# Dense tails of a graph network as one software pipeline, with tower-wise products and batches of four blocks

## The chip, the core and the metric

The kernel runs on one core of one Trainium2 chip. A core has TensorE (PE, matrix products and transposes into PSUM), VectorE (DVE), ScalarE (ACT), GpSimd (POOL, here almost only the issuer of indirect DMAs) and SyncE (SP, the issuer of plain DMAs), each with its own instruction stream, joined by semaphores. The metric is the device time of one execution in microseconds. Everything is fp32.

## The reference

`x` is 3125 x 128. There are 53,125 edges, sorted by target, each node with a self loop. A first layer is a normalised sum over neighbours, then two layers of aggregation with four towers of 32 features:

```
h = relu(layernorm(x)); x = x + relu((h + 2 * segsum(norm * h[src], dst)) @ W.T + b)
y = relu(layernorm(x))
for l in range(2):
    h = layernorm(y) * g1 + c1
    m = tower_product(concat(h[dst], h[src]), W_pre) + b_pre
    aggs = concat(mean(m), min(m), max(m), std(m))            # over the edges of a node
    comb = concat(h, aggs, aggs * amp, aggs * att)            # per tower, 13 x 32 wide
    y = y + (tower_product(comb, W_post) + b_post) @ W_lin + b_lin
    y = y + gelu((layernorm(y) * g2 + c2) @ W1 + b1) @ W2 + b2
out = x + y
```

`amp` and `att` are one number per node each, made from its degree.

## The kernel before

Nodes lie in 25 blocks of 128 rows (NB = 25, P = 128, D = 128). The work is three phases q = 0, 1, 2. Each has an edge scan and, behind it, a dense tail over the blocks.

The edge scan (L421 to L425 on POOL, L580 to L582 on ScalarE, L939 to L953 on VectorE, L390 on SP) gathers the table rows of 416 edge columns, lifts them into PSUM, runs a segmented scan for min, max, sum and sum of squares on VectorE, and stores every running state to `states[q]`. Then one row per partition is mended (L433 to L437), and POOL gathers the last state of each node, one indirect DMA per block, into `nst` (L445). The scan's code is the same before and after.

The dense tails are written as passes over all 25 blocks with `over_blocks`: a list of stages, each with a lag in blocks, the first five blocks written out, the rest in a loop of five blocks per turn. Each engine runs the stages of its part in that order. Between passes the statistics of all 25 blocks have to be complete: `norm_scalars` (L838 to L848) makes mean and variance of 25 columns at once, ScalarE takes the root (L463), VectorE the reciprocal.

Tail 0 has a first pass (`first_rows`, `times_w`, `first_bias`, `first_x`), a relu pass on ScalarE with statistics on VectorE, and the table pass of layer 0. Tail 1 has the aggregate pass and the MLP pass of layer 0 and the table pass of layer 1. Tail 2 has the aggregate pass and the MLP pass of layer 1 and one store of the whole output.

- Aggregate pass, per block: VectorE makes mean, min and max plus the node's own part and the variance (L1055, L1059, L1065), ScalarE the square and the root (L589, L594), TensorE four transposes (L685) and four products of 384 columns with `wagg`, in which W_post and W_lin are folded together (L728), and VectorE adds the three 128-column parts times 1, amp and att (L1070, L1074, L1078) and takes statistics (L817).
- MLP pass, per block: VectorE normalises (L1023), TensorE transposes, ScalarE copies with g2 and c2 (L549), TensorE makes four products with W1 (L742), ScalarE gelu (L607), TensorE four products with W2 (L751), VectorE adds bias and residual (L1091, L1096, L1101).
- Table pass, per block: normalise, transpose, copy, one product of 128 and one of 256 columns (L712, L714), `own` by ScalarE (L566), `bout` and `acc` by VectorE (L1035 to L1042), and a store of `bout` into the next table by SP (L381). POOL begins the next scan when all 25 stores have landed.

## Time and profile before

| | us |
|---|---|
| median of 3 runs | 2111.75 (2111.36 to 2112.68) |
| the profiled execution | 2109.26 |
| its span | 2107.4 |
| POOL busy | 1264.3 (60%) |
| VectorE busy | 1121.8 (53%) |
| ScalarE busy | 570.9 (27%) |
| TensorE busy | 387.5 (18%) |

The shares are means over stages with quite different limits: in the scans POOL and VectorE work and TensorE idles, in the tails it is the other way round. An entry of TensorE in the profile is a half of an fp32 product (two entries for each) or one whole transpose; `PEld` are its weight loads, which run beside. A row of VectorE shows an instruction from its start to the end of its writes, so the next one starts some 0.08 us before the shown end. PEclk in a view by windows is the granted clock of TensorE: 1.00 is 2.4 GHz, 0.50 is 1.2 GHz, and a stretch's number is the mean over its time.

### The profile page before, as it was taken

How to read it: one execution, taken by the hardware profiler on the slowest of the kernel's cores; microseconds unless marked ns; L12 is line 12 of the kernel's file. 1: busy time of each engine (PE TensorE's matmuls, PEld its weight loads, DVE VectorE, ACT ScalarE, POOL GpSimd, SP SyncE). 2: the span in 40 equal slices, each digit the busy share in tenths (PEclk: the TensorE clock that was granted, in tenths of full speed). 3: DMA queues.
4: the chain of work that ended last, by engine and by line, in shares of the span. 5: the costliest groups of instructions: out<-in, count | busy, mean ns of one | idle time of the engine just before them, and what ended most of it. 6: DMA issues, size and time to landing. Idle time of an engine off the chain costs nothing.

```text
span 2107.4 us, 19406 instructions
## 1 busy us (share of the span) xinstructions
PE 387.5 (18%) x1957; PEld 275.8 (13%) x1957; DVE 1121.8 (53%) x3250; ACT 570.9 (27%) x1285; POOL 1264.3 (60%) x1340
## 2 busy tenths in 40 slices
PE   2400000000045000000000088840000000000888
PEld 1300000000023000000000045830000000000557
DVE  6222222222265666666666565556666666665654
ACT  4200000000034333333333233643333333332335
POOL 1777777777642777777777431027777777774200
PEclk8555555555557555555555599975555555555999
DMA  4433333333311676767676531027676767675201
GB/s 111 106 102 107 102 107 102 107 102 107 95 34 62 254 269 255 263 260 266 257 270 256 218 94 31 0 75 265 252 269 256 269 257 267 260 264 211 85 25 32
DMA packets 154517, 354.39 MB, mean 168 GB/s; under 512 B 34336, under 2 KB 102944, under 8 KB 127856
## 3 DMA queue, kind: packets, MB, share of 16 engines
q1 hardware_dynamic: 105760, 255.75, 31.0%
q0 software_dynamic: 45120, 97.80, 17.3%
q10 hardware_dynamic: 3600, 0.47, 0.3%
q14 instruction: 29, 0.24, 0.0%
q8 instruction: 8, 0.13, 0.0%
HBM read 101.39 MB, written 252.51 MB: 168 GB/s over the span
## 4 chain that ended last, share of the span: by engine, by line
POOL 43%; issue 18%; DMA 14%; PE 12%; ACT 8%; DVE 5%; DVEq 1%; ACTq 0%; SPq 0%; POOLq 0%
POOL rows L425 42%; DMA rows<-table,src_i 12%; PE ps L728 4%; PE ps L742 2%; PE ps L751 2%; ACT ps L582 2%; ACT ps L580 2%; ACT ps L581 2%; PE ps L685 1%; POOL rows L445 1%; PE ps L714 1%; PE ps L712 1%; DVE state L945 1%; DVE state L1055 0%; ACT state L607 0%
## 5 line engine op out<-in xcount | busy, mean ns | idle before, releaser
L425 POOL DMA_INDIRECT rows<-table,src_i x1248 | 1180.4, 946 | 595.5 <-issue 341.9
L939 DVE SCALAR_TENSOR_TENSOR state<-state,lim,ps 128x256 f32<-128x256 f32 x832 | 395.4, 475 | 388.5 <-ACT ps L582 388.5
L945 DVE SCALAR_TENSOR_TENSOR state<-state,keep,ps 128x256 f32<-128x256 f32 x832 | 394.2, 474 | 0.0
L953 DVE SCALAR_TENSOR_TENSOR state<-state,keep,rows 128x128 f32<-128x128 f32 x416 | 147.0, 353 | 365.7 <-DMA rows<-table,src_i 323.5
L580 ACT ACTIVATE ps<-rows 128x512 f32<-128x512 f32 x208 | 125.0, 601 | 712.5 <-DMA rows<-table,src_i 588.7
L671 PE MATMUL ps<-ident,state 128*128 128x128 f32 x9 | 2.7, 438 | 1545.8 <-DVE state L945 1060.5
L671 PEld LDWEIGHTS ps<-ident,state 128*128 128x128 f32 x9 | 1.6, 213 | 1546.9 <-DVE state L945 1061.3
L546 ACT COPY turned<-ps 128x512 f32<-128x512 f32 (+1 forms) x75 | 34.9, 466 | 524.9 <-PE ps L685 524.9
L728 PE MATMUL ps<-wagg,turned 128*128 128x384 f32 x400 | 141.3, 498 | 8.3 <-DVE cur L1078 8.3
L445 POOL DMA_INDIRECT rows<-states,end_i x75 | 71.1, 948 | 114.3 <-DVE var L1065 99.0
L582 ACT ACTIVATE ps<-rows 128x512 f32<-128x512 f32 x208 | 123.2, 592 | 0.0
L581 ACT COPY ps<-rows 128x512 f32<-128x512 f32 x208 | 118.8, 571 | 0.0
L728 PEld LDWEIGHTS ps<-wagg,turned 128*128 128x128 f32 x400 | 73.4, 193 | 53.2 <-DVE cur L1078 10.2
L607 ACT ACTIVATE state<-ps,b1c 128x128 f32<-128x128 f32 x200 | 57.0, 368 | 25.2 <-PE ps L742 25.2
L742 PE MATMUL ps<-turned,w 128*128 128x128 f32 x400 | 56.7, 287 | 3.4 <-ACT state L607 2.8
L751 PE MATMUL ps<-w,state 128*128 128x128 f32 x400 | 53.6, 278 | 0.7 <-ACT state L607 0.7
L742 PEld LDWEIGHTS ps<-turned,w 128*128 128x128 f32 x400 | 51.3, 201 | 5.7 <-issue 2.4
L594 ACT ACTIVATE state<-var,epsc 128x128 f32<-128x128 f32 x50 | 20.1, 401 | 114.8 <-DVE var L1065 114.8
L751 PEld LDWEIGHTS ps<-w,state 128*128 128x128 f32 x400 | 49.4, 195 | 1.1 <-ACT state L607 1.1
L1070 DVE SCALAR_TENSOR_TENSOR part<-ps,amp,acc 128x128 f32<-128x128 f32 x50 | 17.5, 351 | 51.4 <-PE ps L728 51.3
L1091 DVE TENSOR_TENSOR part<-ps,b2row 128x128 f32<-128x128 f32 x50 | 14.6, 291 | 52.8 <-PE ps L751 52.8
L685 PE MATMUL ps<-ident,state 128*128 128x128 f32 x200 | 33.4, 292 | 39.3 <-ACT state L594 34.8
(160 smaller groups left out, 779.4 us busy)
## 6 DMA issues: line engine op xcount, KB each, us to landing
states<-state SPq DMA_DIRECT2D x208, 1024.0 KB, 4.2
states<-state SPq DMA_DIRECT2D x104, 256.0 KB, 2.2
rows<-table,src_i POOLq DMA_INDIRECT x1248, 2.6
table<-bout SPq DMA_DIRECT2D x50, 64.0 KB, 1.5
table<-own SPq DMA_DIRECT2D x5, 320.0 KB, 4.6
out<-acc SPq DMA_DIRECT2D x1, 1600.0 KB, 7.1
rows<-states,end_i POOLq DMA_INDIRECT x75, 3.3
w<-in_L_gnn_W SPq DMA_DIRECT2D x1, 512.0 KB, 4.1
```

Source lines behind the costliest of these rows:

```text
L425: pool.indirect_dma_start(rows[:, n % RING, j], None, table[q], bass.IndirectOffsetOnAxis(ap=src_i[:, k:k + 1], axis=0)).then_inc(gathered ...
L445: pool.indirect_dma_start(nst[:, n % U, 0:w], None, states[q], bass.IndirectOffsetOnAxis(ap=end_i[:, n:n + 1], axis=0)).then_inc(nst_in[n ...
L580: nc.scalar.mul(lift[g % 2][:, 0], rows[:, g], -1.0)
L581: nc.scalar.copy(lift[g % 2][:, 1], rows[:, g])
L582: nc.scalar.square(lift[g % 2][:, 2], rows[:, g]).then_inc(lifted, 1)
L607: last = nc.scalar.activation(hid[:, j, c * P:(c + 1) * P], ps_m[j % 2][:, c * P:(c + 1) * P], ACT.Gelu, bias=b1c[:, l, c:c + 1])
L728: last = nc.tensor.matmul(ps_m[j % 2][:, 0:3 * D], turned[:, j, c * D:(c + 1) * D], wagg[:, l, c], start=(c == 0), stop=(c == 3))
L742: last = nc.tensor.matmul(ps_m[j % 2][:, c * P:(c + 1) * P], w1[:, l, c * P:(c + 1) * P], turned[:, j, 0:D], start=True, stop=True)
L751: last = nc.tensor.matmul(ps_o[j % 2][:, 0:D], hid[:, j, c * P:(c + 1) * P], w2[:, l, c], start=(c == 0), stop=(c == DM // P - 1))
L939: nc.vector.scalar_tensor_tensor(out=state[:, g, j, 0:2 * D].rearrange("p (a f) -> p a f", a=2), in0=state[:, pg, pj, 0:2 * D].rearrange(" ...
L945: nc.vector.scalar_tensor_tensor(out=state[:, g, j, 2 * D:4 * D].rearrange("p (a f) -> p a f", a=2), in0=state[:, pg, pj, 2 * D:4 * D].rea ...
L953: nc.vector.scalar_tensor_tensor(out=state[:, g, j, 2 * D:3 * D], in0=state[:, pg, pj, 2 * D:3 * D], scalar=keep[:, bass.ds(k, 1)], in1=ro ...
```

## The change

The scans stay. All three tails are written anew, without loops and without passes that wait for each other.

- Blocks go in batches of four (`BATCHES`, the last has one block). VectorE's elementwise operations on states, residuals and biases take 512 columns at once. Statistics, roots and scalars are made per batch.
- Aggregate products go by tower: `agg` holds, for a block and a tower, the 32 features of mean, min, max and std side by side, one transpose per tower, and one product of 96 columns with `wt` per tower. The products with W_lin are no longer folded in: the sum of the three parts (`scaled` on ScalarE, `merged` and `tower` on VectorE) is transposed once more and multiplied by W_lin, together with the product of h and a folded `whl`.
- Tail 0 is one pipeline of 33 steps, in which the first pass, the relu, the statistics and the table pass of layer 0 follow one another with lags of 0 to 8 steps.
- Tails 1 and 2 have 30 steps over blocks, in which the aggregate pass runs and, in the last ones, the first batch's W1 products. Then comes a loop over seven batches for the MLP. In tail 1 the table pass of layer 1 stands inside that loop, one batch behind.
- Where gelu has begun on ScalarE, the root is made on VectorE by three Newton steps (`refined`), on the last two batches of the aggregate pass and on all of the table pass in tail 1.
- The ring of gathered node states has eight places in place of five, the output is stored by batch, b_lin (and b2 for the last layer) is added to the residual ahead of the scan, nodes without edges read a row of zeros.

The core of the diff, from the new file:

```diff
-                    for c in range(4):
-                        last = nc.tensor.matmul(ps_m[j % 2][:, 0:3 * D],
-                                                turned[:, j, c * D:(c + 1) * D], wagg[:, l, c],
-                                                start=(c == 0), stop=(c == 3))
+                        for t in range(TOWERS):
+                            last = nc.tensor.matmul(ps_m[n % 2][:, t * 3 * FIN:(t + 1) * 3 * FIN],
+                                                    turned[:, n % 3, t * P:(t + 1) * P], wt[:, l, t],
+                                                    start=True, stop=True)
...
+        ring_m = [ps_c]
...
+            def table_mm(l, b, ring):
+                n = BATCHES[b][0]
+                pe.wait_ge(t_copy, l * NQ + b + 1)
+                for i in range(pairs_before(b), pairs_before(b + 1)):
+                    _, j, m = PAIRS[i]
+                    if i >= len(ring):
+                        pe.wait_ge(t_own, l * len(PAIRS) + i - len(ring) + 1)
+                        pe.wait_ge(t_out, l * len(PAIRS) + i - len(ring) + 1)
...
+                for b in range(NQ):
+                    if b + 1 < NQ:
+                        mlp_turn(b + 1)
+                        for c in range(DM // P):
+                            times_w1(b + 1, c)
+                    times_w2(b)
+                    if l + 1 < LAYERS and b >= 1:
+                        table_turn(l + 1, b - 1)
+                        table_mm(l + 1, b - 1, ring_m)
...
+                for b, (n, m) in enumerate(BATCHES):
+                    dve.wait_ge(m_w2, l * NQ + b + 1)
+                    got = ps_o[b % 2][:, 0:m * D].rearrange("p (j f) -> p j f", f=D)
+                    if l + 1 < LAYERS:
+                        after(nc.vector.tensor_tensor(many(cur, n, m), got, many(cur, n, m),
+                                                      ALU.add))
...
+                        moments("table", n, m)
+                        refined("table", n, m, (l + 1) * NQ + b + 1)
+                        table_z(l + 1, b)
...
+                    if b + 2 < NQ:
+                        mlp_z(b + 2)
+                    if l + 1 < LAYERS and b >= 1:
+                        table_out(l + 1, b - 1, ring_m)
```

`mark` and `after` put a wait of VectorE on its own operation. `mlp_z` and `table_z` normalise a batch, `mlp_turn` and `table_turn` transpose it, `table_own` is ScalarE's masked copy and `table_out` VectorE's add of b_pre into `bout`.

TensorE in the MLP stage of tail 1 (`state` holds gelu's result, `zt` and `acc` the turned rows, `m_x` is the residual's semaphore, `t_out` and `t_own` free the one PSUM bank of the table products). Before, one block:

```order
L685 MATMUL ps<-ident,znorm 128x128 [waits turned_a,z_v]
L739 REGISTER_ALU
L742 MATMUL ps<-turned,w 128x128 [waits hid_a,turned_a]
L742 MATMUL ps<-turned,w 128x128 x3
L749 REGISTER_ALU [waits hid_a]
L751 MATMUL ps<-w,state 128x128 [waits xa_v]
L751 MATMUL ps<-w,state 128x128 x3
```

Now, one batch of four blocks and the start of the next:

```order
L811 MATMUL ps<-zt,w 128x512 [waits m_hid,m_copy] x4
L822 MATMUL ps<-w,state 128x128 [waits m_x,m_hid]
L822 MATMUL ps<-w,state 128x128 x15
L750 MATMUL ps<-ident,tnorm 128x128 [waits t_z,t_copy]
L750 MATMUL ps<-ident,tnorm 128x128 [waits t_z] x3
L763 MATMUL ps<-wab,acc 128x256 [waits t_out,t_own,t_copy]
L763 MATMUL ps<-wab,acc 128x256
L763 MATMUL ps<-wab,acc 128x256 [waits t_out,t_own]
L763 MATMUL ps<-wab,acc 128x256
L801 MATMUL ps<-ident,znorm 128x128 [waits m_z,m_copy]
```

The table's transposes and products, a pass of their own before, stand between the W2 products of a batch and the next transposes of the MLP, and wait twice for the bank.

VectorE in the same stage. Before, in the MLP pass of the last layer, one block:

```order
L1091 TENSOR_TENSOR part<-ps,b2row 128x128 [waits out_pe]
L1095 REGISTER_ALU
L1096 ISA [waits xa_v]
L1096 TENSOR_TENSOR cur<-part,cur 128x128
L1100 REGISTER_ALU
L1101 ISA [waits x_v]
L1101 TENSOR_TENSOR acc<-cur,xin 128x128
L1023 ISA [waits turned_pe,norm_v]
L1023 REGISTER_ALU
L1023 TENSOR_SCALAR znorm<-cur,rstd,nmr 128x128
```

Now, the end of one batch in tail 1 and the start of the next, behind the moments and the first two Newton steps:

```order
L973 TENSOR_TENSOR slope<-guess 128x4 [waits prep]
L974 SCALAR_TENSOR_TENSOR slope<-slope,plus 128x4 [waits prep]
L977 SCALAR_TENSOR_TENSOR rstd_table<-slope,guess 128x4 [waits prep]
L951 SCALAR_TENSOR_TENSOR nmr_table<-mean_table,rstd_table 128x4 [waits prep]
L1125 TENSOR_SCALAR tnorm<-cur,rstd_table,nmr_table 128x128 [waits t_turn,norm_table]
L1125 TENSOR_SCALAR tnorm<-cur,rstd_table,nmr_table 128x128 [waits t_turn] x3
L1235 TENSOR_SCALAR znorm<-cur,rstd_mlp,nmr_mlp 128x128 [waits m_turn,norm_mlp]
L1235 TENSOR_SCALAR znorm<-cur,rstd_mlp,nmr_mlp 128x128 x3
L1136 TENSOR_TENSOR bout<-ps,bprerow 128x256 [waits t_own,t_st1]
L1136 TENSOR_TENSOR bout<-ps,bprerow 128x256 [waits t_own]
L1288 TENSOR_TENSOR cur<-ps,cur 128x512 [waits m_w2]
L1290 TENSOR_TENSOR cur<-cur,b2row 128x512 [waits prep]
```

The normalisation for the MLP (L1235) and the table's last add (L1136) stand behind the statistics and Newton steps of the batch whose W2 products have just been added.

VectorE in the aggregate pass. Before, one block (two more L1055, for mean and min, stand ahead of it):

```order
L1055 SCALAR_TENSOR_TENSOR state<-rows,has,own 128x128
L1058 REGISTER_ALU
L1059 SCALAR_TENSOR_TENSOR var<-rows,inv,msq 128x128 [waits sq_a]
L1065 TENSOR_SCALAR var<-var 128x128 [waits var_v]
L1069 REGISTER_ALU
L1070 ISA [waits mm_pe]
L1070 SCALAR_TENSOR_TENSOR part<-ps,amp,acc 128x128
L1074 REGISTER_ALU [waits xa_v]
L1074 SCALAR_TENSOR_TENSOR part<-ps,att,part 128x128
L1078 REGISTER_ALU [waits xb_v]
L1078 TENSOR_TENSOR cur<-ps,part 128x128
```

Now, one step of the four of a batch:

```order
L1246 SCALAR_TENSOR_TENSOR merged<-ps,att,scaled 128x128 [waits s_amp]
L1254 TENSOR_TENSOR cur<-ps,cur 128x128 [waits s_lin]
L1261 TENSOR_TENSOR tower<-ps,merged 128x128 [waits s_ot,s_att]
L1216 TENSOR_TENSOR state<-own,raw 128x16x32 [waits mean_v]
L1223 TENSOR_TENSOR var<-sq,msq 128x512 [waits nst_v,std_a,sq_a]
L1226 TENSOR_SCALAR var<-var 128x512 [waits prep]
L982 BN_STATS bn_mlp<-cur 128x6 [waits s_x]
```

The seven or eight 128-wide operations of a block have become four 128-wide ones in each step and 512-wide ones in three steps of four.

## Rows read from the trace of the kernel before

**Rows 1.** Chain that ended last, in time: start us, us, what; hand-overs of the tails

```profile
583.66 0.97 POOL rows L445
...
667.68 1.53 DMA table<-bout
...
1210.23 0.97 POOL rows L445
...
1211.51 0.95 POOL rows L445
...
1401.74 1.53 DMA table<-bout
...
1943.87 0.96 POOL rows L445
```

**Rows 2.** Windows by stage: us, busy PE, PEld, DVE, ACT, POOL, PEclk, DMA, GB/s

```profile
634.30:669.20 34.90, 26.94 (x125) 18.33 (x125) 24.02 (x100) 18.87 (x50) 0.00 (x0) 0.91 0.16 48
...
1210.23:1308.90 98.67, 82.54 (x300) 48.26 (x300) 61.80 (x225) 29.66 (x75) 23.74 (x25) 0.95 0.23 67
...
1311.40:1364.70 53.30, 50.87 (x425) 49.35 (x425) 25.14 (x94) 40.09 (x127) 0.00 (x0) 0.97 0.00 0
1364.70:1403.30 38.60, 27.57 (x125) 18.57 (x125) 26.11 (x114) 19.29 (x51) 0.00 (x0) 0.91 0.14 43
```

**Rows 3.** Timeline of VectorE at tail 1's aggregate pass end: start us, us, engine, operation

```profile
1308.01 0.35 DVE L1074 SCALAR_TENSOR_TENSOR part<-ps,att,part 128x128 f32<-128x128 f32 x1
1308.39 0.29 DVE L1078 TENSOR_TENSOR cur<-ps,part 128x128 f32<-128x128 f32 x1
1308.60 0.48 DVE L817 BATCH_NORM_STATS2 bn<-cur 128x6 f32<-128x128 f32 x2
...
1309.35 0.20 DVE L831 TENSOR_TENSOR vsum<-bn 128x25 f32<-128x25 f32 x1
1309.58 0.18 DVE L832 TENSOR_SCALAR mean<-mean 128x25 f32<-128x25 f32 x1
...
1311.02 1.12 DVE L1023 TENSOR_SCALAR znorm<-cur,rstd,nmr 128x128 f32<-128x128 f32 x4
```

**Rows 4.** Groups by line, VectorE: busy us, mean ns, idle before; widest tensor_tensor from SBUF

```profile
L895 DVE TENSOR_TENSOR keep<-dst_f 128x415 f32<-128x415 f32 x1 | 0.6, 591 | 0.0
```

**Rows 5.** Timeline of TensorE in the aggregate pass of tail 1

```profile
1243.85 0.65 PE L685 MATMUL ps<-ident,state 128*128 128x128 f32 x4 [0.52 <-ACT state L594]
1244.40 2.84 PE L728 MATMUL ps<-wagg,turned 128*128 128x384 f32 x8
```

**Rows 6.** Timeline of TensorE in the MLP pass of tail 1

```profile
1338.06 1.06 PE L751 MATMUL ps<-w,state 128*128 128x128 f32 x8
1338.95 0.27 PE L685 MATMUL ps<-ident,znorm 128*128 128x128 f32 x1
```

**Rows 7.** Groups by line and shape, ScalarE

```profile
L546 ACT COPY turned<-ps 128x512 f32<-128x512 f32 x50 | 28.3, 566 | 3.0 <-PE ps L685 3.0
L549 ACT ACTIVATE turned<-ps,c2c,g2c 128x128 f32<-128x128 f32 x50 | 23.4, 472 | 3.2 <-PE ps L685 3.2
...
L566 ACT ACTIVATE own<-ps,has 128x128 f32 (+1 forms) x50 | 18.3, 367 | 22.7 <-PE ps L714 22.0
```

**Rows 8.** Timeline of tail 1: first VectorE operation, first transposes of the MLP pass

```profile
1213.56 0.35 DVE L1055 SCALAR_TENSOR_TENSOR state<-rows,inv,own 128x128 f32<-128x128 f32 x1 [6.62 <-DMA rows<-states,end_i]
...
1311.43 0.58 PE L685 MATMUL ps<-ident,znorm 128*128 128x128 f32 x2 [3.84 <-DVE znorm L1023]
```

**Rows 9.** Windows at the start of both MLP passes, columns as in rows 2

```profile
1314.00:1316.00 2.00, 2.00 (x11) 2.00 (x11) 0.00 (x0) 1.67 (x7) 0.00 (x0) 0.50 0.00 0
...
2046.00:2050.00 4.00, 3.71 (x18) 3.70 (x18) 0.00 (x0) 3.37 (x8) 0.00 (x0) 0.50 0.01 2
```

**Rows 10.** Timeline of SP's queue: the first table's stores

```profile
39.61 3.98 SPq L372 DMA_DIRECT2D table<-own  x5
```

**Rows 11.** Timeline of VectorE: start of the last edge scan

```profile
1412.33 0.48 DVE L939 SCALAR_TENSOR_TENSOR state<-state,lim,ps 128x256 f32<-128x256 f32 x1 [10.17 <-ACT ps L582]
```

More of the change, by code:

```diff
@@ L225, in graph_layers @@
         blank = sem("blank")
+        none_in = sem("none_in")
         dst_in = sem("dst_in")
@@ L858, in _, with row_stats @@
+            def row_stats(kind, source, n):
+                return nc.vector.bn_stats(bn[kind][:, 6 * n:6 * n + 6], blk(source, n))
+            dve.wait_ge(x_in, 16)
+            for n in range(NB):
+                last = row_stats("lead", xin, n)
+            after(last)
+            moments("lead", 0, NB)
+            rooted("lead", 0, NB, 1)
             for t, n in enumerate(SEEN_V):
```

1008 lines of the change are left out of this document (604 added, 404 removed).

## The prediction

> **What bounds the kernel now.** I read the chain that ended last first. It hands over at five places [rows 1]: the last node-state gather phase begins at 583.66, 1210.23 and 1943.87 us, and the tables are stored by 669.21 (667.68 + 1.53) and 1403.27. Between a table and the next 1210.23 or 1943.87 lies an edge scan, whose code is the same in both kernels. So the span of 2107.4 is three dense tails, 85.6 (tail 0), 193.0 (tail 1) and 163.5 us (tail 2), together 442.1, and 1665.3 us that the change leaves alone. The busy time by stage comes next [rows 2]: in the aggregate pass TensorE works 82.5 of 98.7 us and VectorE 61.8; in the MLP pass TensorE 50.9 of 53.3; in the table pass nobody is full (27.6, 26.1 and 19.3 of 38.6). Tail 0's first pass follows the gathers, one per 1.25 to 1.28 us [rows 1]. Last I took the prices of single instructions. The reader is to see in the first view where the scans end and how much of the span the change can touch at all, and in the second which engine would be next once TensorE is relieved.
>
> **Prices.** VectorE, start to start [rows 3]: 0.21 us for a 128-wide tensor_tensor, 0.38 for a scaled one that the next waits for, 0.27 for one block's normalisation (four in 1.12), and 0.23 for a tiny operation that waits for its predecessor. The 415-wide tensor_tensor shows 0.59 against 0.29 at 128 [rows 3, 4], 1.05 ns per element, so 512 wide shows 0.69, or 0.61 start to start. Its bounds are 0.51 (the 415-wide one's own, 0.59 less the same overlap of 0.08) and 0.84 (four of 128); I take 0.61, since the slope is between two measured widths. TensorE at full clock [rows 5]: four 384-column products 2.8, two entries for each, and four transposes 0.55; a 128-column product 0.22 (eight entries in 0.89) [rows 6]. A 96-column product is in no row; it lies between 0.17 (by columns) and 0.22 (no gain under 128). ScalarE [rows 7]: 0.47 with scale and bias, 0.37 for the masked copy, and 0.6 for 512 columns, 0.75 with a scale and a bias.
>
> **Aggregate pass.** Before, TensorE bounds it: four transposes and four 384-column products, 3.4 to 3.6 us per block. Now it has four transposes 0.5, four 96-column products 0.67 to 0.89, a transpose 0.11 and two 128-column products 0.44, together 1.7 to 1.95. That removes the bound, and VectorE is next: per block three operations on PSUM and one of statistics, 0.9 with the wait between merged and tower; per batch six 512-wide operations 3.7, a clamp with its wait 0.45, moments (three dependent steps of six operations, and the wait for the statistics) 1.05 and the root's reciprocal and shift 0.5. A batch is 4 x 0.9 + 5.7 = 9.3, or **2.3 us per block**. ScalarE (0.45 + 0.37 + 0.6 + shares, 1.6) stays below. The start gets longer: the first VectorE operation is at 1213.56 [rows 8], block 0 takes 1.9 us to its root, then three blocks wait for the fourth gather (1217.4) and pass as one group of 3.2 us, then the next four for the eighth gather (1222.4), at half clock. I reckon step 8 at 1238.8. Three batches of 9.3 give 1266.7, the last four steps with their small group 7.5, and 2.8 to the first MLP transposes: 1277.0, where the kernel before has 1311.4. The first batch's W1 products sit in four steps (5.6), then the second batch's transposes and copy (1.7), its W1 (3.4) and the first W2 (3.6): **W2 of batch 0 ends at 1291.3**. The Newton roots of the last two batches (12 dependent tiny operations, 2.7 each) lie beside that.
>
> **MLP pass with the table pass inside (tail 1).** The order shows that this doesn't overlap. mlp_z(b+2) stands on VectorE behind everything that waits for W2 of batch b, and TensorE's W1(b+2) needs it; and ring_m has one bank, so the second pair of table products of batch b-1 waits for table_out, which comes still later. So the batch is a circle. VectorE's leg: two adds of 512 at 0.73, statistics 0.85, moments 0.95, Newton 12 x 0.22 + 0.2 = 2.85, two normalisations of four blocks 1.1 each, first table_out 0.4, hand-overs 0.2: 8.9. TensorE's leg at full clock: pair 0.86, transposes with ScalarE's masked copies and mlp_copy behind them 1.6, W1 4 x 0.85 = 3.4, W2 16 x 0.22 = 3.6: 9.5. In VectorE's leg TensorE has some 2.3 us of table work and then stands for over 6 us. The stand of 3.84 us before the MLP pass [rows 8] was followed by half clock (0.50 at 1314 and at 2046) for 3 to 5 us, which costs half of that [rows 9]; I add 2.0. **20.4 us per batch**. From 1291.3: 18.7 (no table yet), 3 x 20.4, 16.5 (the last batch has one block), 10.2, and 10.3 for the drain of two tables: 1408.2, stored 1409.8. Tail 1 is 199.6, **6.6 longer**: 34 us won in the aggregate pass are given back.
>
> **Tail 2.** The same circle without tables. VectorE: two dependent adds 1.46 and a normalisation 1.1, 2.6; hand-over and the last transpose 0.2; mlp_copy 0.85; W1 3.4, W2 3.6: 10.6, against 8.1 for four blocks now (53.3 / 25 x 4 = 8.5 with its start). The stand is 3.4 us; I take two thirds of the clock's price, 1.3 (bounds 0 and 2.4): 11.9. From 1291.3 + 733.6 = 2024.9: 4 x 11.9, 7.9, 0.9, and 2.7 for the last add and a store of one block in place of the whole output: 2084.0. Tail 2 is 140.1, **23.4 shorter**.
>
> Of the chip's clock: each burst began at the low level after both stands that the trace has. The Trainium skill (TensorE: Matmul & The Clock Gate, section "HAM oscillation — how this bites in real kernels") says that bursts of products separated by waits begin throttled every time. By that rule tail 2 would pay 2.0 in each batch and not 1.3, and the time would be 2084.
>
> **Tail 0.** Now one pipeline of 25 + 8 steps, no longer three passes. VectorE per batch: 4 x (0.26 + 0.26 + 0.21 + 0.1), two moments 2.1, two roots 1.1, normalisation 1.1, four statistics 0.9, two table_outs 0.8: 9.3. That is more than the gathers' 4 x 1.25, so VectorE becomes the bound. First operation 586.1, the first eight steps mostly at the gathers' pace to 597.6, four batches of 9.2 to 634.4, the drain of eight steps 19.6, the store 1.5: 655.5. **13.7 shorter**. At half clock TensorE's 9.1 per batch with the bias product would be about level; it then works without pause, as in the table pass, where the clock rose [rows 2].
>
> **Beside other work, at nothing.** Eight more weight loads and three stores of a zero row stand on SP ahead of the first table store, which waits for its blocks until 39.61 [rows 10]; SP would be late only if these eleven took over 15 us. Adding b_lin and b2 ahead of the scan, 3.9 us (tail 0) and 7.7 (tail 1), sits where VectorE idles 10.17 us for the first gathers [rows 11]; uncovered it would cost 3.9 and 7.7. ScalarE's function tables change as often as before. Gathers have a ring of eight and run ahead.
>
> **Sum.** -13.7 + 6.6 - 23.4 = -30.5; span 2076.9. The profiled run took 2109.26 for 2107.4, 1.9 outside the span, and the median of the runs is 2.5 above it: 2111.75 - 30.5 = **2081**. Two ways of counting (0.61 or 0.66 per wide operation, 0.2 or 0.23 per tiny one) move it to 2068 and 2096.
>
> **Rivals.**
> 1. *Batches cheaper than I count, clock kept* (no 2.0 and 1.3: -10 and -6; tiny operations on four columns at 0.18: -4): **2061**. For it: the tiny rows are 25 wide. Chance 0.18.
> 2. *The table pass really hides*: a batch costs TensorE 0.5 + 3.4 + 3.6 + 0.5 + 1.7 and hand-over, 10.5, so tail 1 loses 48: **2033**. Against it stands the order on both engines. 0.04.
> 3. *VectorE dearer in the wide operations* (0.84 each, short runs of 32 elements in the aggregates, or 0.3 lost per step between engines): 0.35 per block in two passes, 0.2 in tail 0, 50 x 0.35 + 25 x 0.2 = +22: **2103**. 0.14.
> 4. *Slower: half clock through all batches.* TensorE's legs of 8 to 9.5 us are cut by stands of 3 to 8; if the clock doesn't come back within one, each batch pays 8.3 in tail 1 and not 2.0, and 7.4 in tail 2 and not 1.3: 5 x 6.3 + 5 x 6.1 = 62, **2143**. It decides from 3 us more per batch on. For it: TensorE stands in between; against: the MLP pass as a whole has 50.9 of 53.3 us busy and ran at 0.97 [rows 2], so the clock was back soon after its start. 0.08.
> 5. Several of 3 and 4 in part cancel the gain, within 0.2%: 0.04.
>
> **Numbers.** Forecast 2081 has 0.52 (its own range 2068 to 2096). A measurement of this kernel can tell about 0.2% (4 us) from no change. Faster: 0.52 + 0.18 + 0.04 + 0.13 (rival 3 but for its last 0.01) = 0.87; same 0.04; slower 0.08 + 0.01 = 0.09. The range 2053 to 2110 leaves out rivals 2 and 4 and a little of each side.
>
> **What would show it.** In the profile after: W2 of the first batch ends 81 us after tail 1's first gather; then TensorE stands over 6 us in each batch with m_z or t_out as releaser, batches 20 us apart in tail 1 and 12 in tail 2; VectorE is over 85% busy in the aggregate pass and TensorE at 0.9 clock or more. Wrong would be: aggregate pass above 2.7 us per block, table products that don't wait, or a clock of 0.5 all through.

## The result, and the profile after

| | before | forecast | after |
|---|---|---|---|
| time, us | 2111.56 | 2081 (2053 to 2110) | **2132.84** (2130.58 to 2136.68, 4 runs) |
| tail 0 | 85.6 | 71.9 | 90.3 |
| tail 1 | 193.0 | 199.6 | 218.8 |
| tail 2 | 163.5 | 140.1 | 160.2 |

The changed kernel takes 1.0106 of the time of the kernel before (95% interval 1.0094 to 1.0119; 2111.56 is that kernel's median in the same session). It is slower by 1.1%, where 30 us less was forecast. The profiled execution took 2133.0 us, with a span of 2131.2.

The hand-overs, as in [rows 1]. First GpSimd's timeline (start us, us, engine, operation), then the chain that ended last:

```profile
580.26 0.97 POOL L489 DMA_INDIRECT rows<-states,end_i  x1 [1.54 <-DMA states<-fixed,fix_i]
...
1211.35 0.97 POOL L489 DMA_INDIRECT rows<-states,end_i  x1 [2.01 <-DMA states<-fixed,fix_i]
...
1971.03 0.96 POOL L489 DMA_INDIRECT rows<-states,end_i  x1 [2.02 <-DMA states<-fixed,fix_i]
```

```profile
668.57 1.99 DMA table<-bout
...
1428.66 1.53 DMA table<-bout
```

Each tail runs from its first gather to its table's landing (670.56, 1430.19) or to the end of the span. They give 90.3, 218.8 and 160.2 us. The scans are what they were (540.8 us each between a table and the next gather; 541.0 and 540.6 before). Tail 0 begins 3.4 us earlier, and each tail ends 18 to 20 us later, counted from its own beginning, than the forecast had it: 18.4 + 19.2 + 20.1 - 3.4 = 54.3, which is the measured span (2131.2) less the forecast one (2076.9).

The windows by stage, as in [rows 2]: tail 0's steady part; tail 1's aggregate pass; two batches of MLP and table pass in tail 1; two MLP batches in tail 2:

```profile
606.80:652.10 45.30, 39.09 (x122) 27.32 (x121) 29.06 (x149) 19.88 (x59) 5.66 (x6) 0.61 0.13 34
1211.35:1294.10 82.75, 61.63 (x408) 55.97 (x409) 52.26 (x180) 38.09 (x91) 25.05 (x25) 0.80 0.28 80
1310.80:1328.90 18.10, 9.96 (x46) 6.75 (x47) 7.23 (x33) 3.52 (x5) 0.00 (x0) 0.72 0.00 0
1348.40:1369.60 21.20, 13.50 (x58) 8.94 (x57) 7.96 (x35) 5.55 (x10) 0.00 (x0) 0.76 0.05 13
2068.90:2079.90 11.00, 8.28 (x44) 5.72 (x44) 2.41 (x6) 3.52 (x5) 0.00 (x0) 1.00 0.09 25
2079.90:2092.60 12.70, 9.98 (x44) 6.31 (x44) 2.41 (x6) 3.52 (x5) 0.00 (x0) 0.87 0.07 21
```

In the aggregate pass no engine is full: VectorE works 52.3 of 82.8 us, TensorE 61.6, ScalarE 38.1. In three steady batches of it (1246.30 to 1282.20) VectorE works 26.1 of 35.9 us and TensorE 27.0, at a granted clock of 0.95. That is the shape of a kernel whose engines wait for each other in turn. The timeline of the aggregate pass (all engines, some rows left out) shows at which instruction:

```profile
1266.43 0.43 DVE L1226 TENSOR_SCALAR var<-var 128x512 f32<-128x512 f32 x1
...
1266.89 0.72 ACT L622 ACTIVATE state<-var,epsc 128x512 f32<-128x512 f32 x1 [2.09 <-DVE var L1226]
1267.51 0.35 ACT L655 ACTIVATE tower_t<-ps,bpostc 128x128 f32<-128x128 f32 x1
1267.76 0.36 ACT L663 ACTIVATE scaled<-ps,amp 128x128 f32<-128x128 f32 x1
1268.01 0.58 ACT L670 COPY turned<-ps 128x512 f32<-128x512 f32 x1
1268.15 0.35 DVE L1246 SCALAR_TENSOR_TENSOR merged<-ps,att,scaled 128x128 f32<-128x128 f32 x1 [1.10 <-ACT scaled L663]
...
1268.65 1.13 PE L851 MATMUL ps<-wt,turned 128*128 128x96 f32 x8 [1.67 <-ACT turned L670]
```

ScalarE's root of a batch's variances (L622) stands for 2.09 us for VectorE's clamp, which is the last thing VectorE does for the aggregates in a step. Behind that root, in ScalarE's own queue, are the three operations that everyone needs for the next step: the copy of the towers, the scaled part and the copy of the turned aggregates. So VectorE then stands 1.10 us for `scaled`, and TensorE 1.67 for `turned`. Grouped by who waits for whom, for 44 us of the pass (total us, times, longest):

```profile
DVE merged L1246 <- ACT scaled L663: 11.7, 12, 1.1
PE ps L851 <- ACT turned L670: 9.7, 7, 1.7
ACT state L622 <- DVE var L1226: 8.1, 4, 2.1
ACT scaled L663 <- PE ps L851: 7.5, 8, 1.0
```

In tail 2's MLP pass TensorE's timeline has both halves of the forecast circle, the stand for the normalisation and the low clock behind it (eight entries of W1 in 5.40 us, 3.70 at full clock in the batch before):

```profile
2070.73 1.01 PE L801 MATMUL ps<-ident,znorm 128*128 128x128 f32 x4 [1.86 <-DVE znorm L1235]
2072.61 3.70 PE L811 MATMUL ps<-zt,w 128*128 128x512 f32 x8 [0.87 <-ACT zt L632]
...
2081.74 1.01 PE L801 MATMUL ps<-ident,znorm 128*128 128x128 f32 x4 [1.86 <-DVE znorm L1235]
2083.62 5.40 PE L811 MATMUL ps<-zt,w 128*128 128x512 f32 x8 [0.87 <-ACT zt L632]
2088.85 3.73 PE L822 MATMUL ps<-w,state 128*128 128x128 f32 x32
```

### The profile page after: what moved, and what is told of

It is laid out like the page before. It is cut to its first block, busy times and chain, and to the rows that moved or that the text cites. A ratio compares the mean times of both kernels' runs of the same rounds, so it can differ in the third digit from the quotient of the medians.

```text
span 2131.2 us, 16579 instructions
## 1 busy us (share of the span) xinstructions
PE 354.1 (17%) x1793; PEld 267.3 (13%) x1793; DVE 1105.7 (52%) x3247; ACT 540.7 (25%) x1085; POOL 1264.9 (59%) x1340
## 4 chain that ended last, share of the span: by engine, by line
POOL 39%; DMA 17%; issue 16%; PE 11%; ACT 9%; DVE 7%; ACTq 0%; DVEq 0%; SPq 0%; POOLq 0%
POOL rows L467 39%; DMA rows<-table,src_i 15%; PE ps L811 3%; PE ps L822 2%; ACT ps L612 2%; ACT ps L610 2%; ACT ps L611 2%; PE ps L763 2%; PE ps L851 2%; PE ps L779 1%; ACT turned L670 1%; PE ps L861 1%; PE ps L777 1%; ACT scaled L663 0%; DMA states<-state 0%
## 5 line engine op out<-in xcount | busy, mean ns | idle before, releaser
L584 ACT COPY turned<-ps 128x128 f32<-128x128 f32 x25 | 6.6, 265 | 551.2 <-PE ps L785 551.1
L851 PE MATMUL ps<-wt,turned 128*128 128x96 f32 x400 | 66.1, 317 | 28.8 <-ACT turned L670 26.1
L851 PEld LDWEIGHTS ps<-wt,turned 128*128 128x128 f32 x400 | 57.5, 221 | 39.4 <-ACT turned L670 39.2
L811 PE MATMUL ps<-zt,w 128*128 128x512 f32 (+1 forms) x112 | 56.6, 650 | 12.9 <-ACT zt L632 12.9
L763 PE MATMUL ps<-wab,acc 128*128 128x256 f32 x100 | 42.8, 587 | 38.2 <-DVE bout L1136 31.5
L643 ACT ACTIVATE state<-ps,b1c 128x512 f32<-128x512 f32 (+1 forms) x56 | 35.4, 641 | 26.7 <-PE ps L811 25.9
L1246 DVE SCALAR_TENSOR_TENSOR merged<-ps,att,scaled 128x128 f32<-128x128 f32 x50 | 17.4, 349 | 46.7 <-ACT scaled L663 46.6
L763 PEld LDWEIGHTS ps<-wab,acc 128*128 128x128 f32 x100 | 27.5, 296 | 48.1 <-issue 32.6
L1136 DVE TENSOR_TENSOR bout<-ps,bprerow 128x256 f32<-128x256 f32 (+1 forms) x26 | 10.7, 413 | 41.4 <-ACT own L575 41.4
```

Source lines behind the costliest of these rows:

```text
L763: last = nc.tensor.matmul(ring[i % len(ring)][:, k * 2 * D:(k + 1) * 2 * D], blk(turned_h, n + j + k), wab[:, l], start=True, stop=True)
L811: nc.tensor.matmul(ring_h1[q % 3][:, 0:m * P], w1[:, l, c * P:(c + 1) * P], zt[:, b % 2, 0:m * P], start=True, stop=True).then_inc(m_w1, 1)
L851: last = nc.tensor.matmul(ps_m[n % 2][:, t * 3 * FIN:(t + 1) * 3 * FIN], turned[:, n % 3, t * P:(t + 1) * P], wt[:, l, t], start=True, sto ...
```

## The experiments

Each kernel is the changed kernel with the edit shown. Ratios are to the kernel before on the same chip, where the changed kernel has 1.0106; 0.001 is 2.1 us.

### The circle of the MLP pass

**z_early**, the normalisation of batch b+2 in front of the wait:

```
                 for b, (n, m) in enumerate(BATCHES):
+                    if b + 2 < NQ:
+                        mlp_z(b + 2)
                     dve.wait_ge(m_w2, l * NQ + b + 1)
...
-                    if b + 2 < NQ:
-                        mlp_z(b + 2)
```

> Against the changed kernel (2132.8 us). One edit: VectorE normalizes the MLP products of batch b+2 ahead of its wait for the W2 products of batch b, no longer behind it. Theory of the serial circle (the prediction's): the W1 products of a batch are started late only because the normalization of two batches ahead stands behind everything that follows the W2 wait; then TensorE's stands of 3.7 to 5.4 us per batch in the MLP pass of tail 2 go, which is 12 us of its five periods (11.0 and 12.7 us), and tail 1 gains little, 0 to 8 us, since its MLP products have one bank and wait for the table pass: 2113 to 2121 us. Rival (the MLP pass is bound by TensorE at the granted clock): nothing, 2131 to 2135 us.

Measured: 2105.28 us, ratio 0.9971 (0.9959 to 0.9983), 27.6 us less. Tail 1 became 7.7 us shorter and tail 2 17.7. Tail 2's MLP batches take 8.60 us in place of 11.0 and 12.7, at full clock, with TensorE busy for 7.73:

```profile
1318.30:1339.50 21.20, 14.52 (x57) 9.28 (x56) 7.99 (x35) 5.56 (x10) 0.00 (x0) 0.68 0.04 13
2069.30:2077.90 8.60, 7.73 (x47) 5.58 (x46) 2.41 (x6) 3.53 (x5) 0.00 (x0) 1.00 0.11 30
```

In tail 1 only the first batch became shorter (8.6 us in place of 18.1). The next three take 21.3, 20.9 and 20.7 us where the changed kernel has 19.5, 21.2 and 19.4, since the table products still have one bank. In tail 2 it is more than the 12 us of the theory, because the clock came along. The changed kernel had W1 at half clock in two batches (1.7 us more each) and the last 40 entries of W2 in 6.71 us; z_early has them in 4.63. Without the stand all of tail 2's batches were at full clock.

**ring2**, two banks for the table products of layer 1 (the expectations call them the MLP products, wrongly: the ring holds the table products made inside the MLP pass, and the turned table rows move to another bank):

```
-        ring_m = [ps_c]
+        ring_m = [ps_c, ps_s]
+        turn_to = [ps_s, ps_t[0]]
```

> Against the changed kernel (2132.8 us). One edit: the MLP products get two banks in place of one, the normalization stays where it is. Theory of the serial circle: the normalization of batch b+2 behind the W2 wait still closes it, so tail 2 stays as it is (160 us) and tail 1 gains at most the wait for the bank, 0 to 10 us: 2123 to 2133 us. Rival (the single bank alone makes the circle): 25 us or more less in tail 1, 2108 us or less.

> Against the changed kernel (2132.8 us). z_early, and the MLP products in two banks in place of one (the turned table rows of tail 1 go to a bank that the aggregate pass no longer uses). Theory of the serial circle: both links of it are cut, the six batches of MLP and table pass in tail 1 run at TensorE's own work, 13 to 15 us in place of 18.1 to 21.2, so 25 to 35 us less there, and 12 less in tail 2: 2085 to 2096 us. Rival (only the place of the normalization matters): the time of z_early. Rival (TensorE bound at the granted clock): 2131 to 2135 us.

Measured: ring2 2126.03 us, ratio 1.0066 (1.0049 to 1.0082); **z_ring**, both edits, 2067.56 us, ratio 0.9787 (0.9759 to 0.9816). In ring2 tail 1 became 13.3 us shorter, of which tail 2 gave back 6.4. Of 65 us in z_ring, 28 come from the order and 7 from the banks, each alone; 30 appear only when both are made. By tail the order alone takes 7.7 us from tail 1, the banks alone 13.3, and both together 49.1; tail 2, which has no table products, needs the order only (17.7 alone, 16.4 with both). So in tail 1 the circle had two links, and either of them alone kept it closed. TensorE's longest stand in a batch with table products shows it, in the changed kernel, in z_early (waits for the bank) and in ring2 (waits for the normalisation):

```profile
1356.73 2.04 PE L763 MATMUL ps<-wab,acc 128*128 128x256 f32 x4 [5.97 <-DVE bout L1136]
```

```profile
1325.64 2.04 PE L763 MATMUL ps<-wab,acc 128*128 128x256 f32 x4 [4.94 <-DVE bout L1136]
```

```profile
1335.81 1.16 PE L802 MATMUL ps<-ident,znorm 128*128 128x128 f32 x4 [4.01 <-DVE znorm L1236]
```

Three windows of z_ring, two batches of tail 1 and one of tail 2:

```profile
1319.00:1330.90 11.90, 10.08 (x58) 7.43 (x57) 7.90 (x35) 5.34 (x10) 0.00 (x0) 1.00 0.08 23
1330.90:1342.90 12.00, 10.18 (x59) 7.54 (x58) 7.91 (x35) 5.45 (x10) 0.00 (x0) 1.00 0.08 23
2030.00:2038.60 8.60, 7.73 (x47) 5.58 (x46) 2.41 (x6) 3.53 (x5) 0.00 (x0) 1.00 0.11 30
```

A batch of tail 1 went from 18.1 to 21.2 us to 12.0. The same 58 entries of TensorE that filled 13.5 us at a clock of 0.76 fill 10.1 at 1.00.

### The aggregate pass

**act_late**, ScalarE's squares and roots one step later, behind the next step's copies:

```
-                        if piece_at(g, 0) == s:
+                        if piece_at(g, 0) + (g > 2) == s:
                             square_mean(g)
-                        if piece_at(g, 3) == s:
+                        if piece_at(g, 3) + (g > 2) == s:
                             root_var(g)
-                    if (b := batch_at(s - 5)) is not None and b < ROOTED:
+                    if (b := batch_at(s - 6)) is not None and b < ROOTED:
```

(VectorE's read of the batch root moves from `s - 6` to `s - 7`.)

> Against the changed kernel (2132.8 us). One edit, ScalarE's alone in the aggregate pass: the squares and the variance root of a tower group, and the batch root, are issued one step later, behind the scaling and the copies of the next step, so that none of them stands waiting for VectorE ahead of work that VectorE waits for; VectorE reads the root one step later. Theory of the ScalarE queue: VectorE's stands of 0.9 to 1.1 us per step, 2.65 us of a batch of 11.95 above the predicted 9.3, go; the batch takes 9.4 to 10.0 us, 8 to 10 us less in each of the tails 1 and 2, less or nothing in tail 0: 2110 to 2118 us. Rival (TensorE's clock and its products set the batch): period 11.5 to 12 us, 2128 to 2135 us.

Measured: 2118.09 us, ratio 1.0021 (1.0008 to 1.0034), 14.7 us less. Two windows, the steady part of tail 1's aggregate pass and an MLP batch of tail 2:

```profile
1235.00:1288.00 53.00, 49.84 (x378) 44.25 (x378) 44.88 (x174) 35.66 (x83) 8.60 (x9) 0.98 0.18 51
2060.30:2074.10 13.80, 11.10 (x44) 6.82 (x44) 2.42 (x6) 3.52 (x5) 0.00 (x0) 0.75 0.06 19
```

TensorE's timeline in that pass has its 96-column products 2.24 us apart:

```profile
1256.63 1.13 PE L851 MATMUL ps<-wt,turned 128*128 128x96 f32 x8
...
1258.87 1.13 PE L851 MATMUL ps<-wt,turned 128*128 128x96 f32 x8
...
1261.12 1.13 PE L851 MATMUL ps<-wt,turned 128*128 128x96 f32 x8
```

A batch takes 9.0 us in place of 11.95. That is the forecast 9.3, and VectorE is now busy for 44.9 of 53.0 us, 85%. Counted from the tail's first gather, W2 of batch 0 ends 12.4 us earlier in tail 1 and 11.1 in tail 2. Of that tail 2 gave back 7.8: its MLP batches took 13.8 us at a granted clock of 0.75, where the changed kernel took 11.0 at 1.00 and 12.7 at 0.87 for the same 44 entries. ring2 has the same in its last two, 13.6 at 0.75. So the queue order on ScalarE is shown as the cause of the 11.95 us; TensorE's clock is not, as it was 0.95 before the edit and is 0.98 after it. Tail 2 keeps the gain only where its circle is open too, as in all5 below.

### The fill, and the clock in it

From the first gather to the steady part tail 1 is 6.4 us behind the forecast and tail 2 5.5, and in tail 1 TensorE is at 0.50 until 1235. **awake** puts dummy products (512 columns, results unread) ahead of the tails, six ahead of tail 0 and nine ahead of each of the others; **fill** puts eight more inside the fill, on top of the kernel all5 below:

```
                 last_states(l + 1)
+                for _ in range(9):
+                    nc.tensor.matmul(ps_o[1], ident[:], w1[:, 0], start=True, stop=True)
...
                         g = first_of(s)
+                        for _ in range((4, 3, 1)[s] if s < 3 else 0):
+                            nc.tensor.matmul(ps_c, ident[:], w1[:, 0], start=True, stop=True)
```

> Against the changed kernel (2132.8 us). Nothing is moved; in the stand of TensorE ahead of each tail it is given dummy products of 512 columns whose results nobody reads: 6 ahead of tail 0, 9 ahead of tails 1 and 2. Theory of the cold fill: TensorE begins each tail at the granted clock 0.50 (0.50 from 1199 to 1235 us) because it stood before, and that costs the late step 8, 6 us in each of the tails 1 and 2 and up to 8 in tail 0; with work ahead of it the fill runs at a higher clock: 2112 to 2125 us. Rival (the dummies end before the tail's work is dense, or the fill waits for gathers and VectorE anyway): 2129 to 2136 us.

> Against the kernel with all five edits (2042.6 us). Eight more dummy products of 512 columns, inside the fill of tails 1 and 2: 4 ahead of the first aggregate transposes, 3 ahead of block 1's, 1 ahead of block 2's. Theory (dummies ahead of the tail did nothing because TensorE stood 4.7 and 2.3 us after them and fell to 0.50 again, and the fill from 1225 to 1235 is TensorE's own work at 0.50, 9.0 busy of 10): bridged, the fill runs near full clock, 3 to 6 us less in each of the tails: 2031 to 2037 us. Rival (the clock is at 0.50 there whatever TensorE did before, or the fill waits for its gathers): 0 to 4 us more, 2042 to 2047 us.

Measured: awake 2133.85 us, ratio 1.0108 (1.0086 to 1.0130), nothing; the clock was 0.71 in the mean from 1195 to 1215 and 0.50 again from 1220 on. fill 2040.34 us, ratio 0.9664 (0.9636 to 0.9693) against 0.9676 of all5, 2.2 us for both tails together, though the clock was now at its full level. The window 1225 to 1235 of all5, then of fill:

```profile
1225.00:1235.00 10.00, 9.04 (x40) 8.00 (x40) 5.97 (x13) 4.26 (x10) 4.17 (x5) 0.50 0.54 154
```

```profile
1225.00:1235.00 10.00, 7.41 (x53) 6.05 (x54) 5.86 (x13) 4.71 (x11) 4.61 (x5) 1.00 0.54 141
```

Counted from the first gather, VectorE reaches step 8 at 32.3 and 31.2 us in fill and at 33.2 and 33.6 in all5 (tail 1, tail 2), so the clock was worth 0.9 and 2.4 us there. What bounds the fill at full clock stands in fill's timeline:

```profile
1231.48 0.43 DVE L1233 TENSOR_SCALAR var<-var 128x512 f32<-128x512 f32 x1
1231.95 0.72 ACT L623 ACTIVATE state<-var,epsc 128x512 f32<-128x512 f32 x1 [1.75 <-DVE var L1233]
...
1232.72 0.55 PE L868 MATMUL ps<-ident,state 128*128 128x128 f32 x3 [1.34 <-ACT state L623]
```

The aggregates of blocks 4 to 7 are cut into four pieces that VectorE makes behind the products of blocks 0, 1 and 2, and block 4's transposes wait for the last piece. The fill is a chain of pieces bound to steps. best2 (below) makes these pieces one step earlier: from block 2's products to step 8 it takes 11.0 us in both tails where fill takes 12.8. So the low clock was the smaller part of the delay in tail 1. There act_late took 2.0 us of the 6.4, the clock 0.9, and with the earlier pieces step 8 comes at 30.1 for the forecast 28.6; what holds the last 1.5 us is not shown.

### Tail 0

Here four edits were tried. **out9**: VectorE adds the table's bias row at step s - 9, not s - 8. **nobias**: the K = 1 product of b0 is left out, so the output lacks b0 in layer 0. **nobias_out9**: both. **split0** (on all5): the table products of a batch in two steps.

```
-                if (b := batch_at(s - 8)) is not None:
+                if (b := batch_at(s - 9)) is not None:
                     table_out(0, b, ring_f)
...
+                if (b := batch_at(s - 8)) is not None:
+                    table_mm(0, b, ring_f, slice(1, 9))
                 if (b := batch_at(s - 7)) is not None:
-                    table_mm(0, b, ring_f)
+                    table_mm(0, b, ring_f, slice(0, 1))
...
-                                     start=True, stop=False)
-                    nc.tensor.matmul(ps_m[n % 2][:, 0:D], ones[0:1, :], b0row[0:1, :],
-                                     start=False, stop=True).then_inc(f_mm, 1)
+                                     start=True, stop=True).then_inc(f_mm, 1)
```

> Against the changed kernel (2132.8 us). In tail 0 VectorE adds the table's bias row one step later, behind another block's work, so that ScalarE's copies have a step's time. Theory of the VectorE stands (it stands 2.5 and 1.2 us per batch for them): tail 0 takes 8.5 to 9.5 us per batch in place of 11 to 12, 10 to 14 us less: 2119 to 2123 us. Rival (at granted clock 0.50 TensorE itself is busy 10.3 of 11.0 us, and binds tail 0): 0 to 4 us less, 2129 to 2133 us.

> Against the changed kernel (2132.8 us). Tail 0 without the product of b0 (a row of ones by the bias row, 0.79 us at granted clock 0.50 for each block): the output lacks b0 in layer 0. Theory (tail 0 is bound by TensorE's sum of work at the half clock, busy 10.3 of 11.0 us): with 3.2 us per batch less, the batches take 8.5 to 9.5 us in place of 11 to 12, 10 to 15 us less: 2118 to 2123 us. Rival (VectorE's and ScalarE's chain of the table sets the batch): at most 4 us less, 2129 to 2133 us.

> Against the changed kernel (2132.8 us). Tail 0 without the product of b0 (the output lacks b0 in layer 0) and with the table's bias row added one step later by VectorE. Theory (two limits near 11 us stand side by side in tail 0's batch: TensorE's sum at the half clock, 10.3, and VectorE's work of 7.4 with its stands of 3.7 for ScalarE's copies of the table; each edit alone took one away and left the other): together the batches take 8 to 9.5 us, 18 to 22 us less with the 6.7 us that the fill gained without the product: 2111 to 2118 us. Rival (a third chain binds, as the one from VectorE's statistics over ScalarE's roots): the batches stay at 11 us and the time at 2124 to 2132 us.

> Against the kernel with all five edits (2042.6 us). In tail 0 the table products of a batch, and ScalarE's copies of them, are made in two steps of 2 us in place of one of 4. Theory (what is left of tail 0's 11 to 12 us per batch is one long stretch of 3.8 us of TensorE at the half clock, during which VectorE and ScalarE run dry): 1 to 1.5 us less per batch, 4 to 8 us in all: 2035 to 2039 us. Rival (TensorE's sum of work at the half clock, 10.3 of 11.0 us, binds, whatever the order): within 2 us of 2042.6.

Measured, two runs each: out9 2131.46 us, ratio 1.0097 (1.0077 to 1.0117), nothing that can be told; nobias 2134.37 us, ratio 1.0092 (1.0070 to 1.0114), about 3 us by the ratio, which is within its interval; nobias_out9 2127.78 us, 1.0077 (1.0058 to 1.0095), 6 us; split0 2048.38 us, 0.9703 (0.9674 to 0.9731) against 0.9676, 6 us worse. In split0 the clock was 0.50 through tail 0's steady stretch (all5: 0.61) and TensorE was busy for 42.5 of 45.3 us; why it stayed low is not shown. out9 has the same stretch as the changed kernel, TensorE 39.3 us at 0.61, and in it VectorE stands 14.9 us for the next block's product in place of 14.3 for ScalarE's copies. The same window of tail 0 in nobias and nobias_out9:

```profile
606.80:652.10 45.30, 29.33 (x84) 19.71 (x84) 29.18 (x155) 19.61 (x58) 3.77 (x4) 0.61 0.11 31
```

```profile
606.80:652.10 45.30, 26.57 (x90) 17.70 (x90) 31.85 (x173) 19.68 (x60) 3.84 (x4) 0.77 0.13 37
```

Without the bias product TensorE has 10 us less in this stretch and a batch still takes 11.4, VectorE standing for ScalarE's copies of the table. With both edits a batch takes 10.3, against the forecast 9.2, which is neither the theory's 8 to 9.5 nor the rival's 11. What remains is in that kernel's timeline: TensorE works through eight table products in one piece, and VectorE stands 2.6 us for the next block's product behind them.

```profile
622.11 3.29 PE L763 MATMUL ps<-wab,acc 128*128 128x256 f32 x8 [0.24 <-ACT acc L564]
...
625.24 0.38 PE L777 MATMUL ps<-folded,turned 128*128 128x128 f32 x2
...
625.66 0.29 DVE L1151 SCALAR_TENSOR_TENSOR xin<-ps,xin 128x128 f32<-128x128 f32 x1 [2.60 <-PE ps L777]
```

The total fell less than tail 0 did. Tail 0 became 10.2 us shorter in nobias_out9 and 5.6 in nobias; tail 1 gave back 1.2 and 0.7 of it, and tail 2 3.1 and 2.7.

**fed0** (on all5) gives TensorE a dummy product of 256 columns per block where it would stand for ScalarE's copy:

```
+                    nc.tensor.matmul(ps_m[n % 2][:, D:3 * D], ident[:], w1[:, 0, 0:2 * D],
+                                     start=True, stop=True)
                     pe.wait_ge(f_copy, n + 1)
```

> Against the kernel with all five edits. One edit more, in tail 0: TensorE makes a dummy product of 256 columns per block while it would stand for ScalarE's copy. Theory (tail 0 is bound by TensorE at the half clock, which it keeps because it stands in every step): the clock goes up and stays, the batches take 9 to 9.5 us, 8 to 12 us less than with the five edits. Rival (the clock stays at 0.50 and the dummies only add their 0.8 us to a busy engine): 3 to 8 us more.

Measured: 2041.81 us, ratio 0.9672 (0.9653 to 0.9692), 0.8 us less than all5, which is nothing that can be told. Yet two batches ran at full clock and took 9.8 us each:

```profile
622.70:632.50 9.80, 8.74 (x41) 6.11 (x41) 7.32 (x38) 4.72 (x15) 0.00 (x0) 1.00 0.12 33
632.50:642.30 9.80, 8.74 (x42) 6.11 (x41) 7.32 (x38) 4.76 (x16) 0.00 (x0) 1.00 0.10 28
```

Tail 0 took 88.9 us as in all5: its first table products came 1.9 us later and the first two batches took 1.1 us more, which is what the dummies cost where the clock was low.

### All together

**all5** is z_ring, act_late, awake and out9 in one kernel.

> Against the kernel before (2111 us) and against the changed kernel (2132.8 us). All edits together: normalization of two batches ahead in front of the W2 wait, two banks for the MLP products, squares and roots of ScalarE one step later, dummy products ahead of each tail, tail 0's bias row one step later. If the savings add (65 us of the first two together, 12 us in each of the aggregate passes, up to 6 per tail of the dummies, 0 to 10 in tail 0): 2020 to 2044 us. Rival (they are savings of the same waits, or TensorE falls to the half clock where the stands are shorter, as in the MLP pass of tail 2 with ScalarE's roots late, whose batches took 13.8 us at 0.76): 2050 to 2065 us.

Measured: **2042.57 us**, ratio 0.9676 (0.9660 to 0.9693), 90 us below the changed kernel. Against z_ring it won 11.9 us in tail 1, 11.8 in tail 2 and 1.5 in tail 0. The first two are act_late's, so z_ring's 65 and these 24 add; awake and out9 are worth at most the 1.5. With the circle open tail 2's batches are 8.6 us again, so nothing is given back to the clock.

**turn_early** turns the table rows of batch b-1 ahead of the W2 products of batch b.

```
-                    times_w2(b)
                     if l + 1 < LAYERS and b >= 1:
                         table_turn(l + 1, b - 1)
+                    times_w2(b)
+                    if l + 1 < LAYERS and b >= 1:
                         table_mm(l + 1, b - 1, ring_m)
```

> Against the kernel with all five edits (2042.6 us). In the MLP and table passes of tail 1 TensorE turns the table rows of batch b-1 ahead of the W2 products of batch b, no longer behind them, so that ScalarE's copy of them lies beside the W2 products. Theory (the batches of 12.0 us are TensorE's order: 10.2 busy and two stands of about 0.9 for ScalarE's copies): one stand goes, 4 to 5 us less over five batches: 2037 to 2039 us. Rival (VectorE's statistics of the table pass are late, and the W2 products then stand behind a wait for them): same or up to 10 us more.

Measured: 2046.84 us, ratio 0.9695 (0.9667 to 0.9723), 4 us worse, the rival. Batches went from 12.0 to 10.9 us as hoped, but the second went from 8.6 to 10.9 and the last two from 13.7 together to 21.6, as TensorE now stood for VectorE's statistics there. Tail 1 as a whole became 3.0 us longer.

**best** adds to all5 the dummies of fill and fed0, turn_early without the last batch, and the aggregates of blocks 4 to 7 one step earlier (the expectations call them statistics):

```
-    return a + min(m - 1, (0, 1, 2, 2)[piece])
+    return a + min(m - 1, ((0, 0, 1, 1) if g == 2 else (0, 1, 2, 2))[piece])
```

**best2** leaves out fed0's dummies and turns early only from b = 2 on.

> Against the kernel before (2111 us). The five edits, the dummy products inside the fill (-2.2 us measured), tail 0's dummy product per block (-0.8 measured), the table rows turned ahead of the W2 products for all batches but the last (12.0 to 10.9 us per batch measured, so -4), and in the aggregate passes the statistics of blocks 4 to 7 one step earlier, where VectorE stood 2.3 us for ScalarE (-1.3 per tail). If they add: 2031 to 2036 us. Rival (they share waits, or the clock falls again): 2037 to 2043 us.

> Against the kernel before, and the kernel with five edits (0.9676 of it). The five edits, the dummy products inside the fill of tails 1 and 2, the statistics of blocks 4 to 7 one step earlier, the table rows turned ahead of the W2 products only for the batches in which nothing stands for them (b = 2 to the last but one), and no dummy products inside tail 0. Theory (the last version lost 4 us in tail 0, whose clock its dummies did not hold, and 2.2 us where the second batch stood for its table rows): ratio 0.963 to 0.965. Rival (the early turning only moves the wait to the last batches, and the rest is worth 2 us): 0.966 to 0.967.

Measured: best 2042.03 us, ratio 0.9656 (0.9643 to 0.9669); best2 2041.01 us, ratio 0.9660 (0.9647 to 0.9674). They can't be told from each other, and hardly from all5. In best tail 0's last table products end at 670.6 (all5: 666.3), in best2 at 666.4. W2 of batch 0 ends 84.0 us after tail 1's first gather in best2, 86.2 in fill and 87.1 in all5. All three beat both kernels by 3.2 to 3.4% of the kernel before and more of the changed one.

## Why the prediction was wrong

**Tail 0 to 2 as the whole of the change: right.** The scans took what they took, within 0.3 us each.

**Prices: right but for one.** VectorE's 512-wide operations start 0.60 to 0.61 us apart (1263.05 to 1263.66, 1265.11 to 1265.71). Eight entries of 96 columns take 0.97 from start to start at full clock (1268.65 to the transposes at 1269.62), where eight of 128 columns take 0.89 [rows 6]. A 96-column product thus costs 0.24 us, a little above the upper bound of 0.22: here fewer than 128 columns brought nothing.

**The aggregate pass: the step that failed.** The prediction said of it "ScalarE (0.45 + 0.37 + 0.6 + shares, 1.6) stays below" and took VectorE's own 9.3 us per batch as the period. ScalarE's sum was right and beside the point. Its queue has roots that wait for the end of VectorE's step, ahead of copies that VectorE needs to begin its next one, so the two engines took turns: 11.95 us per batch. The three steady batches are 8.0 us too long, and the last four steps take 10.3 us in tail 1 and 9.6 in tail 2 where the forecast has 7.5: 10.8 and 10.1 us together. It is also the sign that the prediction had named, an aggregate pass above 2.7 us per block: it took 2.99. Moved by one step, the period is 9.0. The term was read from the sum of an engine's work where it had to be read from the order of two queues, and the order was there to be read before.

**The fill: mis-sized, by 6.4 us in tail 1 and 5.5 in tail 2.** I let VectorE reach step 8 at +28.6 us; it came at +35.0 and +34.1. The forecast reckoned the groups' work and the gathers, not that the pieces of the third group stand behind the products of three blocks. I first took the half clock for the cause; fill had the full clock and won 0.9 and 2.4 us, and the pieces one step earlier 1.8 in each tail. W2 of batch 0 ended 99.4 us after tail 1's first gather, where 81.1 were forecast; beside the fill and the period, 1.1 us of this lie between the last steps and W2. The drain of the last two tables took 1.0 us more than forecast.

**The MLP pass in tail 1: right in mechanism and size.** The circle was forecast with 18.7, 20.4, 20.4, 20.4 and 16.5 us. Between ends of W2 (1310.8, 1328.9, 1348.3, 1369.6, 1389.0, 1407.1) there are 18.1, 19.5, 21.2, 19.4 and 18.1. The clock's price of 2.0 us per batch came as 0.9 us on the second pair of table products in the four that have one (2.04 us for four entries, 1.13 at full clock), 1.5 and 1.8 on W1 in the first and the third, and 1.6 on W2 in the last. z_ring shows that both links, the order and the bank, had to go. Rival 2 would have had 10.5 us per batch with the overlap; with it a batch takes 12.0, since TensorE stands about 0.9 us twice for ScalarE's copies.

**Tail 2's circle: 11.9 forecast, 11.0 and 12.7 in turn.** The sum is right and its two terms are not: without the clock a batch takes 11.0 where 10.6 were forecast, and the clock costs 1.7 in every second batch, 0.85 in the mean, where 1.3 was put in each. That they cancel is luck. The price from the kernel before, where both bursts behind a stand began at the low clock, does not carry over to shorter stands: the products at 2072.61 stood behind the same 1.86 us as those at 2083.62, and had the full clock. Behind the last batch the forecast is 3.2 us short, most of it since the last 40 entries of W2 ran at half clock (6.71 us, 4.63 in z_early).

The Trainium skill (TensorE: Matmul & The Clock Gate, section "HAM oscillation — how this bites in real kernels") describes the low clock at the start of every burst for a kernel whose products wait some 3 to 5 us each time. The trace agrees where TensorE stood that long: the second pair of table products, behind stands of 4.94 to 5.97 us in tail 1, began at half clock in each of five batches. It did so behind one of 2.36 us too, and in tail 2, where TensorE stood 1.86 and 0.87 us, W1 paid in every second batch.

**Tail 0: the forecast 9.2 us per batch is 11.3.** "VectorE becomes the bound" failed as in the aggregate pass. The first table products begin 26.3 us after the first gather, where the forecast implies 18.5 (its step 8 and two steps more), and five periods of 11.3 for 9.2 are 10.6: together the 18.4 that are missing. nobias assigns 5.6 of the 7.8 in the fill to the bias product at the low clock. The hope that TensorE "works without pause, as in the table pass, where the clock rose" failed: it was busy for 39.1 of 45.3 us at a mean of 0.61. In the steady part two limits lie side by side, TensorE's sum at the low clock and VectorE's stands for the table, and one edit alone only uncovers the other. What the last 1.1 us of a batch over 9.2 would take, short of the full clock, stays open.

**The rivals.** None was it, and the measured time lies above all of them but the fourth. Rival 3 had "0.3 lost per step between engines" as a mishap beside dear wide operations and priced it at 22 us; it was the right kind of loss, but 0.66 us per step and without the dear wide operations, and I had not looked for the queue that makes it. Rival 4's half clock through all batches did not come.

## What to carry to other kernels

An engine's sum of work bounds a pipeline stage only if no queue holds work for the next step behind a wait for the end of this one: before such a sum is trusted, write one step of each engine's queue in order and follow who waits for whom round the circle. Put every instruction that waits for another engine's late work behind those that the other engine needs early; here two such moves and one more PSUM bank turned a loss of 1.1% into a gain of 3.2%. When two links hold a circle closed, or two limits lie at the same height, taking one away shows only a small part of what both are worth (7.7 and 13.3 us alone, 49.1 together in tail 1), so such edits are to be tried together as well as alone.

## What the runs showed of the hardware

The granted clock is a second state that an unrelated edit can change. The same 44 entries of tail 2's MLP batch took 11.0 us at 1.00, 12.7 at 0.87 and 13.6 to 13.8 at 0.75 in three kernels whose MLP pass in tail 2 is the same code (the changed kernel, ring2, act_late); act_late's eight runs spread from 2110.8 to 2118.7, and which batches were slow in the runs without a profile is not known. Where only the stand of 0.9 us for ScalarE's copy is left, as in z_early and z_ring, all of tail 2's batches were at 1.00.

Dummy products raise the clock (0.71 ahead of the tail, 1.00 in the fill and for two batches of tail 0). That was worth 2.2 us of the whole time in the fill and nothing that can be told in the other two places: ahead of the tail the clock had fallen again before the dense work, in the fill a chain of VectorE's pieces was late, and in tail 0 the dummies cost as much as they won.
